# A transformer layer with KAN experts: half of the KAN weight split moved into the self attention, and routing in pieces

**Trace summary.** How to read it: one execution, slowest core, us unless ns; L and a number is a source line. 1 busy time by engine, 2 the same in 40 slices (tenths; PEclk the granted TensorE clock), 3 DMA queues, 4 the chain that set the end, 5 groups by cost and what they waited for, 6 DMA issues and landing times. The chain is left out here.

```text
span 2430.0 us, 37921 instructions
## 1 busy us (share of the span) xinstructions
PE 2090.1 (86%) x12304; PEld 1641.4 (68%) x12304; DVE 1526.2 (63%) x2948; ACT 1123.2 (46%) x1606; POOL 651.2 (27%) x532
## 2 busy tenths in 40 slices
PE   2898899489999996976969694889999999999995
PEld 1565555355555545765858583778988998898895
DVE  8666665465565546585837481666776776777674
ACT  2666666246565551321212121544664664565552
POOL 3222121424133113068777762000000001001001
PEclk9999999789999996888989796999999999999997
DMA  2000000100000008075757689999998999999962
GB/s 73 1 1 0 0 0 1 56 18 27 10 17 1 0 1 225 33 247 189 262 181 264 202 302 342 422 369 356 385 389 344 384 386 353 377 386 372 357 265 70
DMA packets 142039, 465.69 MB, mean 192 GB/s; under 512 B 20803, under 2 KB 92738, under 8 KB 112656
## 3 DMA queue, kind: packets, MB, share of 16 engines
q1 hardware_dynamic: 134960, 457.68, 49.5%
q0 software_dynamic: 7008, 7.18, 1.6%
HBM read 379.39 MB, written 87.56 MB: 192 GB/s over the span
## 5 line engine op out<-in xcount | busy, mean ns | idle before, releaser
L1777 PE MATMUL psum<-k_w,k_basis_h 128*128 128x256 f32 (+1 forms) x3648 | 815.4, 320 | 35.4 <-DVE k_basis_l L1851 35.4
L1777 PEld LDWEIGHTS psum<-k_w,k_basis_h 128*128 128x128 f32 x3648 | 600.0, 190 | 95.8 <-DVE k_basis_l L1851 18.3
L1777 PE MATMUL psum<-k_w,k_basis_l 128*128 128x256 f32 (+1 forms) x1824 | 581.0, 319 | 0.0
L1777 PEld LDWEIGHTS psum<-k_w,k_basis_l 128*128 128x128 f32 x1824 | 345.5, 189 | 28.2
L1746 ACT ACTIVATE k_square<-k_a,marks 128x1024 f32<-128x1024 f32 x152 | 173.8, 1143 | 386.8 <-DVE k_a L1870 302.0
L1724 POOL DMA_INDIRECT out<-k_Y,k_token x38 | 66.5, 1749 | 882.7 <-DVE k_Y L1918 791.6
L1851 DVE SCALAR_TENSOR_TENSOR k_basis_l<-k_square,k_basis_h 128x1024 fp32r<-128x1024 f32 x228 | 279.4, 1226 | 7.8
L819 DVE CUSTOM_DVE_ANT_0 psum<-psum,x_mask_bias 128x512 f32<-128x512 f32 x256 | 176.3, 704 | 142.6 <-PE psum L596 111.2
L1487 ACT ACTIVATE m_hidden<-psum,m_b 128x512 f32<-128x512 f32 x128 | 88.1, 688 | 370.1 <-PE psum L1427 332.6
L1749 ACT ACTIVATE k_square<-k_square 128x1024 f32<-128x1024 f32 x228 | 242.1, 1062 | 7.2
L822 DVE TENSOR_REDUCE s_neg_max<-psum 128x1 f32<-128x512 f32 x256 | 168.2, 687 | 97.7 <-PE psum L596 97.7
(11 more groups left out here) (319 smaller groups left out, 3700.9 us busy)
## 6 DMA issues: line engine op xcount, KB each, us to landing
k_w<-w_split SPq DMA_DIRECT2D x76, 2048.0 KB, 9.7
k_w<-w_split SPq DMA_DIRECT2D x152, 1024.0 KB, 8.4
c_raw<-in_kan_sl_W SPq DMA_DIRECT2D x64, 512.0 KB, 5.9
w_split<-c_high SPq DMA_DIRECT2D x64, 512.0 KB, 2.9
w_split<-c_low SPq DMA_DIRECT2D x64, 512.0 KB, 4.0
listed<-d_blank SPq DMA_DIRECT2D x1, 8712.0 KB, 28.4
k_taken<-listed SPq DMA_DIRECT2D x20, 264.0 KB, 2.8
x_mask<-in_mask SPq DMA_DIRECT2D x4, 1024.0 KB, 5.4
```

The source lines that it names most:

```text
L1777: ins = pe.matmul(o, x[:, r, q, at], w[:, part, q, :], start=(first and q == 0 and i == 0 and opens), stop=(last and q == 3 and i == 2), s ...
```

**Old kernel.**

| what | value |
|---|---|
| time, median of 3 runs | 2423.89 us (2422.0 to 2429.83) |
| profiled execution, its own time | 2431.87 us |
| span of its profile | 2430.0 us |
| TensorE busy | 2090.1 us, 86% of the span |
| VectorE busy | 1526.2 us, 63% |
| ScalarE busy | 1123.2 us, 46% |
| GpSimd busy | 651.2 us, 27% |

**Reference program.**

```python
x = x + attention(layernorm(x), ...)                    # self attention, 16 heads of 16
x = x + cross_attention(layernorm(x), ctx, mask, ...)
x = x + ffn(layernorm(x), ...)

def ffn(x, ...):                                        # T = 2048 tokens
    probs = softmax(x @ gate_W)                         # 8 experts
    rw, sel = top_k(probs, 2); rw = rw / rw.sum(-1)
    w_full = sum(one_hot(sel, 8) * rw[..., None], axis=1)
    mlp_out = gelu(x @ mlp_W1[e] + b1) @ mlp_W2[e] + b2           # experts 0-3: 256 -> 1024 -> 256
    basis0 = 1 - tanh((layernorm0(x)[..., None] - grid) / 2)**2   # experts 4-7: 8 grid points
    z      = basis0 @ kan_sl_W0[e] + b0                           # 2048 -> 512
    basis1 = 1 - tanh((layernorm1(z)[..., None] - grid) / 2)**2
    kan    = basis1 @ kan_sl_W1[e] + b1                           # 4096 -> 256
    return einsum("eth,te->th", concat(mlp_out, kan), w_full)
```

**Change tried.** The pieces are halved to 128 x 512, 32 for each KAN expert. Sixteen of each expert's are split during the self attention, four in each of the 16 head groups (4 batches of 4), and sixteen during the MLP stage. There are four raw buffers in place of two, and the loads run three pieces ahead. Each batch is routed in its own MLP turn, in smaller pieces spread over the blocks `f`; only its normed rows and their transposes are made late in the turn before. The dispatch moves from turn 3 to turn 4. Some semaphores are merged. Cut to its core:

```diff
@@ attention
+    SPLIT_AT = (1, 2, 3, 7)
+            split = KanSplit(nc, ctx, "c0", const, dram, store, 0, 16, const["split"])
...
+            if not cross:
+                @block.sync
+                def _(sp):
+                    split.begin(sp)
+                    for e in range(E):
+                        split.move(sp, e)
+                    split.settle(sp)
...
+                        if not cross and u in SPLIT_AT:
+                            split.cut(pool, b, len(SPLIT_AT) * g + SPLIT_AT.index(u))
@@ experts
-CHUNK = 1024
-CHUNKS = E * (KC * G * F2 + C2 * G * D) // CHUNK
+CHUNK = 512
+CHUNKS = (KC * G * F2 + C2 * G * D) // CHUNK
...
-            split = KanSplit(nc, inner, dram, store)
+            split = KanSplit(nc, inner, "c1", const, dram, store, 16, CHUNKS - 16, const["split"], E * 16)
@@ class KanSplit
+    RAW = 4
...
-        self.raw, self.high, self.low = sb("raw"), sb("high", F32R), sb("low", F32R)
+        self.raw, self.high, self.low = sb("raw", self.RAW), sb("high", 2, F32R), sb("low", 2, F32R)
...
+    def begin(self, sp):
+        for n in range(self.RAW - 1):
+            self.fetch(sp, 0, n)
+
+    def move(self, sp, e):
+        for n in range(self.each):
+            over, ahead = divmod(n + self.RAW - 1, self.each)
+            if not (over and isinstance(e, int) and e == E - 1):
+                self.fetch(sp, e + over, ahead)
+            self.keep(sp, e, n)
...
+    def cut(self, pool, e, n):
+        raw, high, low = self.raw[:, n % self.RAW], self.high[:, n % 2], self.low[:, n % 2]
+        pool.wait_ge(self.raw_in[n % self.RAW], 16 * (e * (self.each // self.RAW) + (self.done + n) // self.RAW) + 16)
+        if self.done or not (isinstance(e, int) and e == 0 and n < 2):
+            pool.wait_ge(self.kept[n % 2], 32 * (e * (self.each // 2) + (self.done + n) // 2))
+        pool.sem_inc(self.const["pool_waited"], 1)
+        pool.tensor_scalar(high, raw, 1.0, 0.0, ALU.mult, ALU.add).then_inc(self.high_ready, 1)
+        pool.wait_ge(self.high_ready, self.done + e * self.each + n + 1)
+        pool.sem_inc(self.const["pool_waited"], 1)
+        pool.tensor_tensor(low, raw, high.bitcast(F32), ALU.subtract).then_inc(self.low_ready, 1)
@@ mlp_experts
-    TENSOR_AT, SCALAR_AT, VECTOR_AT = (3, 5, 7), (3, 5, 7), (1, 2, 4, 5, 7)
+    TENSOR_AT, SCALAR_AT = ("logits", "", "", "", "biases", "", "transposes", ""), ("exp", "", "", "", "shares", "", "copy", "")
+    VECTOR_AT = ("top", "chances", "places", "shares", "h0", "biases norm", "", "")
...
-                split.cut(pool, chunks_of[0])
+                for n in range(split.each):
+                    split.cut(pool, 0, n)
                 split_weights(1)
                 dispatch.send_first(pool)
...
@@ TensorE
-                for stage in router.tensor(pe, 0):
-                    stage()
-                chunks(0, 1)
+                router.tensor(pe, 0)["transposes"]()
+                chunks(0, True)
...
@@ VectorE
-                        if isinstance(turn, int) and turn == B - 1:
+                        if isinstance(turn, int) and turn == B:
                             if f == 0:
                                 dispatch.choose(dve)
-                            elif f == 4:
+                            elif f == 2:
                                 dispatch.find_places(dve)
-                            elif f == 6:
+                            elif f == 5:
                                 dispatch.name_groups(dve)
```

More of the change, by code:

```diff
@@ L897, in __init__, with experts @@
         self.w1 = nc.dram_tensor("w1_split", (E, U1, P, 2 * 4 * D), F32).ap()
-def experts(nc, X, psum, const, dram, out):
+def experts(nc, X, psum, const, dram, store):
     with ExitStack() as ctx:
@@ L999, in biases @@
             ins.then_inc(bias_psum, 1)
-        return h_transposes, logits, biases
+        return {"transposes": h_transposes, "logits": logits, "biases": biases}
     def scalar(act, b):
@@ L1020, in copy_shares @@
             act.copy(sharesT[:].rearrange("e t p -> e (t p)"), pair[0:N8, 1, :]).then_inc(sharesT_ready, 1)
-        return copy_h, exponentials, copy_shares
+        return {"copy": copy_h, "exp": exponentials, "shares": copy_shares}
     def low_part(pool, b):
@@ L1115, in add_biases @@
             dve.tensor_tensor(Xb, Xb, pair.rearrange("p k (t d) -> p (k t) d", d=D), ALU.add).then_inc(x_done, 1)
-        return norm_h, norm_h0, top_logit, find_shares, add_biases
+        return {"steps": settled, "norm": norm_h, "h0": norm_h0, "top": top_logit, "chances": find_chances, "places": find_places,
+                "shares": find_shares, "biases": add_biases}
     made = Router()
@@ L1207, in find_places @@
         dve.tensor_scalar(self.rows[:, :, D + 1], r.pair_share[:, :, 0], -1.0, None,
-                          ALU.mult).then_inc(self.first_ready, 1)
+                          ALU.mult).then_inc(self.shares_ready, 1)
     def name_groups(self, dve):
@@ L1227, in name_groups, with send @@
         settled(dve.tensor_scalar(self.table[:, 0, :], self.begin[:], float(SPARE), None, ALU.min))
-    def send(self, pool, k, sent):
+    def send(self, pool, k):
         for t in range(NT):
@@ L1233, in send @@
                 out_offset=bass.IndirectOffsetOnAxis(ap=self.index[:, 2 * t + k:2 * t + k + 1], axis=0),
-                in_=self.rows[:, t, :], in_offset=None, bounds_check=SPARE - 1, oob_is_err=False).then_inc(sent, 16)
+                in_=self.rows[:, t, :], in_offset=None, bounds_check=SPARE - 1, oob_is_err=False).then_inc(self.sent, 16)
     def send_first(self, pool):
-        pool.wait_ge(self.first_ready, 1)
+        pool.wait_ge(self.shares_ready, 1)
         pool.wait_ge(self.cleared, 16)
-        self.send(pool, 0, self.first_sent)
+        self.send(pool, 0)
@@ L1241, in send_second @@
     def send_second(self, pool):
-        pool.wait_ge(self.first_sent, 16 * NT)
+        pool.wait_ge(self.sent, 16 * NT)
         pool.tensor_scalar(self.rows[:, :, D + 1], self.router.pair_share[:, :, 1], -1.0, 0.0,
-                           ALU.mult, ALU.add).then_inc(self.second_ready, 1)
-        pool.wait_ge(self.second_ready, 1)
-        self.send(pool, 1, self.second_sent)
-class KanSplit:
[L1252 to L1259, removed]
-        self.raw, self.high, self.low = sb("raw"), sb("high", F32R), sb("low", F32R)
[L1261 to L1288, removed]
-                         ).then_inc(self.kept[n % 2], 16)
[L1291 to L1305, removed]
@@ new lines, in send_second, with split_signals, sem, __init__ @@
+                           ALU.mult, ALU.add).then_inc(self.shares_ready, 1)
+        pool.wait_ge(self.shares_ready, 2)
+        self.send(pool, 1)
+def split_signals(nc, ctx):
+    def sem(what):
+        return ctx.enter_context(nc.semaphore(f"c_{what}"))
+    return ([sem(f"raw_in{i}") for i in range(KanSplit.RAW)], [sem("kept0"), sem("kept1")],
+            sem("high_ready"), sem("low_ready"))
+class KanSplit:
+    RAW = 4
+    def __init__(self, nc, ctx, name, const, dram, store, first, each, signals, done=0):
+        def sb(what, depth, dt=F32):
+            return ctx.enter_context(nc.sbuf_tensor(f"{name}_{what}", [P, depth, CHUNK], dt))
+        assert each % self.RAW == 0
+        self.const, self.dram, self.store, self.first, self.each = const, dram, store, first, each
+        self.raw, self.high, self.low = sb("raw", self.RAW), sb("high", 2, F32R), sb("low", 2, F32R)
+        self.raw_in, self.kept, self.high_ready, self.low_ready = signals
+        self.done = done
+    def ends_of(self, e, n):
+        one, i = bass.ds(e, 1), self.first + n
+        if i < KC * G:
+            c, g = divmod(i, G)
+            src = self.dram["kan_sl_W0"].rearrange("e (c p g) n -> c g e p n", p=P, g=G)[c, g, one]
+            src = src.rearrange("o p n -> p o n")
+            dst = self.store.w0.rearrange("e u p (x q n) -> u x q e p n", x=2, q=4)[g // 2, :, 2 * c + g % 2, one]
+            return src, [dst[x].rearrange("o p n -> p o n") for x in range(2)]
+        c, pair = divmod(i - KC * G, G // 2)
+        at = slice(2 * pair, 2 * pair + 2)
+        src = self.dram["kan_sl_W1"].rearrange("e (c p g) n -> c e p g n", p=P, g=G)[c, one, :, at, :]
+        src = src.rearrange("o p g n -> (o p) g n")
+        dst = self.store.w1.rearrange("e g p (x q n) -> x q e p g n", x=2, q=4)[:, c, one, :, at, :]
+        return src, [dst[x].rearrange("o p g n -> (o p) g n") for x in range(2)]
+    def fetch(self, sp, e, n):
+        src, _ = self.ends_of(e, n)
+        if self.done or not (isinstance(e, int) and e == 0 and n < self.RAW):
+            sp.wait_ge(self.low_ready, self.done + e * self.each + n - self.RAW + 1)
+        sp.dma_start(self.raw[:, n % self.RAW].rearrange("p (g n) -> p g n", g=src.shape[1]), src
+                     ).then_inc(self.raw_in[n % self.RAW], 16)
+    def keep(self, sp, e, n):
+        _, dst = self.ends_of(e, n)
+        sp.wait_ge(self.low_ready, self.done + e * self.each + n + 1)
```

(100 more changed lines are left out.)

46 lines of the change are left out of this document (23 added, 23 removed).

**After the run.** The edit saved 4.4% of the run time.

The changed kernel takes 2319.98 us as the median of 4 runs (2318.11 to 2322.64), against 2426.03 us (2422.0 to 2429.83) for the kernel before. The ratio is 0.9564, with a 95% interval of 0.9543 to 0.9584. The profiled execution has a span of 2319.2 us, after 2430.0 us.

The account below looks back on a forecast made before the run. The prediction took TensorE, held back by GpSimd, as the expert stage's bound. It summed 70 + 9 + 5 + 18 - 6 = 96 us, less a few for VectorE waits; 2424 - 96 = 2328 us, between 2296 and 2358.

Parts of the forecast that it names:

- main mechanism: In the expert stage, TensorE waits 64.3 us for weights behind GpSimd's KAN pieces; moving half the splitting out removes this.
- The 70 us for waits and clock: At later MLP experts, TensorE's 64 us of waits for split weights go, with some lost clock: about 70 us gained.
- the 64 us go: Sixteen half pieces take GpSimd about 40 us, fitting beside four turns of 23 us, so TensorE's weight waits vanish.
- The 9 us at the start: First products of the expert stage start once batch 0's low part is there, not at 946.70 us: 9 us gained.
- The 5 us for the routed turns: Routed MLP turns take 35 us instead of 36.6, but there are now four: net gain about 5 us.
- The 18 us at the end: Behind the last MLP product, half of TensorE's idle time while the last KAN pieces are cut goes: 18 us gained.
- The 6 us charged to the self attention: In the self attention, 64 half pieces of 1.8 us cost 6 us for delayed items and a slower VectorE.
- the stated way to a slower kernel, 64 stops of 2 us: Pieces block GpSimd's queue in the self attention: 128 us lost, about 2455 us in all; chance of slower 0.05.
- The few us for new waits on VectorE: In the routed turns, VectorE as second limit brings new waits, taking a few us off the 96 us gain.

**Why the prediction was right, and where it was wrong.**

The prediction was 2328 us within 2296 to 2358, and the kernel took 2320 us. Its main mechanism held. Of the five terms of its sum one came out about as said, three were mis-sized and one was not there, and part of the nearness is luck.

**The main cause** of the gain is that half of the KAN weight splits left GpSimd's queue in the MLP stage for the self attention, where they cost nothing. With all pieces back in the MLP stage and everything else as changed, the kernel took 2482.9 us, 163 us more (some 16 us of it probably because loads of MLP weights then fell inside GpSimd's blocks and stopped it for 9.0 and 7.2 us). TensorE's wait for MLP weights was then 132.5 us and its wait at the start of the KAN stage 43.2 us; with the move they are 15.1 and 7.0 us, and before the change they were 64.3 and 30.4 us. The split change alone, with the old routing, took 2316.6 us, as fast as all of it. A kernel that moves half of the large pieces, with the piece size and the buffers of before, was not run.

**The 70 us for waits and clock: right in kind, but too large.** The prediction said that sixteen half pieces would take GpSimd about 40 us, fit beside four turns, and that "the 64 us go". From the first output addition of turn 3 to the last addition of the stage the time fell by 379.1 - 321.6 = 57.5 us. The waits themselves fell by 64.3 - 15.1 = 49.2 us; that leaves 8.3 us for the clock and shorter waits on VectorE, where about 6 us had been put down. The granted clock was 1.00 between the first additions of turns 4 and 12, after 0.90 and 0.89 in its two halves. The two later waits (21.8 and 26.3 us) went, and their stretches became 25.7 and 27.9 us shorter. The one at the second expert stayed, 15.1 us after 16.1. Two things were missed. The block took 47.5 us, 2.97 us for a piece, because with two output buffers pieces waited for a write-back; with four it took 35.4 us, that wait was gone, and the kernel ran in 2309.2 us. And the first block does not have four turns to itself: it starts only behind the low part of the last batch, at 1043 us, when TensorE starts turn 3, and TensorE was ready for the weights 33.5 us later. With 8 pieces there in place of 16 the time from turn 3 to turn 4 was 31.4 us and not 47.9, though the kernel took 2322.4 us, as a later block then had a wait of 16.8 us.

**The 9 us at the start: right.** TensorE's first product came 8.3 us earlier (946.70 to 938.43 us), in a stage that began 1.2 us later.

**The 5 us for the routed turns: too small, and the turns before were misread.** The prediction took the old turns at 36.6 us each from the stretch between the first product and 1038.16 us, and expected 35. The new turns came out so: 34.3 and 34.1 us between the first additions of turns 1, 2 and 3. The old ones took 39.5 and 50.6 us there. The longer one runs beside the pieces, which begin at 1040.5 us, behind the stretch that the prediction had read; in it VectorE's split of the hidden values held TensorE up for 9.0 us at once. So these two turns gained 21.8 us and not 5. Which part of the change made it can't be divided up, as each alone makes most of it: with the new routing alone the two turns took 69.0 us together, with the new splitting alone 75.7, with both 68.3 and before 90.1. A part of it is the clock. Between the first additions of turns 1 and 2, where none of these kernels cuts a piece, the granted clock was 0.78 before, 0.90 with the splitting alone and 0.95 with the new routing, and TensorE was busy 35.2, 31.3 and 30.2 us with the same 181 or 182 matmuls. Why it was higher with the splitting alone stays open.

The faster turns are not worth their size at the end of the stage. The new routing alone made the kernel slower, 2439 us against 2427.5, ratio 1.0051. TensorE was ready for the second expert's weights 20.8 us sooner, but these stand in GpSimd's queue behind a block of pieces that ended 6.7 us later, and the wait rose from 16.1 to 43.4 us. With the moved pieces in place the stage took 455.1 us with the new routing and 450.7 with the old.

**The 18 us at the end: right in kind, too small.** Between the last addition and the first KAN matmul 30.3 us became 6.9, a gain of 23.4 us. The prediction took half of the old idle time off. But GpSimd's last piece was cut 17 us behind the last addition before (1476.7 us), and is cut 32 us ahead of it now (1342.2 us), so nothing of the tail is left to GpSimd.

**The 6 us charged to the self attention: not there.** With the pieces the stage behind the two attentions begins at 925.7 us, and at 926.0 us in the kernel that splits nothing there. GpSimd had room in its queue (29.9 of 50 us busy with the pieces), and from 60 to 420 us TensorE waited 2.3 us for it, after 1.5 us before. By the same measure the stated way to a slower kernel, 64 stops of 2 us, did not occur.

In sum 70 + 9 + 5 + 18 - 6 = 96 came out as 57.5 + 7.5 + 21.8 + 23.4 and nothing to pay, 110 us by the traces. The first term was 12.5 us too large, and three others were 16.8, 5.4 and 6 us too small or too careful. That these largely cancelled was luck, and a part of why 2328 us lies so near to 2320. The few us for new waits on VectorE, which the prediction named, stand in no term of its sum. They did not come: TensorE's waits in this stage for the split hidden values and for the additions to X fell from 20.8 and 9.6 us to 2.0 and 4.3.

**What to carry to other kernels.**

When an engine's in-order queue holds both urgent and deferrable work, look at what stands ahead of the urgent item and when it starts: work moved to a stage where that engine and the DMA had room was free here, and faster work upstream of such a queue only lengthened the wait at it (the new routing alone lost 12 us). A block of side work has a limit in each gap, and pieces taken out of one gap must go where there is room: with 8 pieces taken out of the first gap and 4 of them put in the third, a wait of 16.8 us came up there. When blocks on one queue are cut anew, the queue that issues their transfers has to be cut in the same places: 7.3 us of stop in that block came from MLP weight loads that had not moved with it. Pipelined copies need buffers on the side that waits. Before the change, with two load buffers, GpSimd waited for loads (72.5 us in 43 waits from 1130 us on). With four for the loads and two for the stores it waited for stores, and two more for the stores gave 10.8 us.

**What the runs showed of the hardware.**

In these traces VectorE and GpSimd held each other up, until an instruction of the other was over. The cast `m_hid_h` took 0.43 us and the subtraction `m_hid_l` 0.69 us undisturbed. With the large pieces (the kernel with the routing alone), VectorE and then GpSimd in the same 6 us:

```profile
1057.22 2.18 DVE L1526 CAST m_hid_h<-m_hidden 128x512 fp32r<-128x512 f32 x1
1059.43 1.52 DVE L1528 TENSOR_TENSOR m_hid_l<-m_hidden,m_hid_h 128x512 fp32r<-128x512 f32 x1
```

```profile
1056.72 2.40 POOL L1317 TENSOR_TENSOR c_low<-c_raw,c_high 128x1024 fp32r<-128x1024 f32 x1
1059.37 1.05 POOL L1315 TENSOR_SCALAR c_high<-c_raw 128x1024 fp32r<-128x1024 f32 x1 [0.25 <-DMA c_raw<-in_kan_sl_W]
```

The cast begins inside GpSimd's subtraction and ends 0.28 us behind it; the next subtraction begins at GpSimd's next instruction and ends 0.53 us behind that. In the kernel before, all 23 casts that began inside a GpSimd subtraction of a piece ended 0.28 or 0.29 us behind it, and all 20 of VectorE's subtractions that began so ended 0.55 us behind it. It goes the other way too: in the changed kernel 13 GpSimd casts of a piece that began inside VectorE's `m_hid_l` ended 0.48 or 0.49 us behind it and took 0.70 to 1.06 us, in place of 0.62. The 64 additions to X, which read PSUM, took 0.47 to 0.49 us each, beside GpSimd as alone. The Trainium skill, "SBUF — State Buffer", section "SBUF: two separate sides", calls the port pair that the two share "an exclusive lock, not a bandwidth split": it goes to whoever starts first for the whole instruction, where VectorE's is in a two-port mode or has two SBUF inputs and GpSimd's reads SBUF. These traces agree: the casts and the subtractions were held up, the additions were not.

The mean cast fell from 857 to 641 ns and the mean subtraction from 1082 to 910 ns with the change. The size of the pieces did most of it. With all pieces in the MLP stage and the new routing, the means were 839 and 1118 ns with pieces of 1024 columns, and 723 and 919 ns with the same work in pieces of 512; with half of these moved away they were 641 and 910 ns.

Halving the pieces was not free. With all of them in the MLP stage, under the new routing, the kernel took 2439 us with 64 pieces of 1024 columns and 2482.9 us with 128 of 512, four raw buffers and two output buffers. In their first blocks a large piece took 5.29 us and a half one 2.84 us; two stops of GpSimd, 9.0 and 7.2 us, came on top in the second kernel, behind MLP weight loads in the middle of a block. With four output buffers and half of the pieces moved away, a half piece took 2.2 to 2.4 us, below half of a large one. That points to the buffers rather than to the size of the transfers; the kernel with all pieces in the MLP stage was not tried with four.
